# Four one-row openings per group of score blocks, separate banks for them, and one pair of score matmuls in row halves

**Profile.** How to read it: one execution, slowest core, us unless ns; L and a number is a source line. 1 busy time by engine, 2 the same in 40 slices (tenths; PEclk the granted TensorE clock), 3 DMA queues, 4 the chain that set the end, 5 groups by cost and what they waited for, 6 DMA issues and landing times.

```text
span 2537.9 us, 50244 instructions
## 1 busy us (share of the span) xinstructions
PE 2385.4 (94%) x12980; PEld 1696.7 (67%) x13092; DVE 1484.9 (59%) x3418; ACT 1040.4 (41%) x2131; POOL 1695.4 (67%) x1619
## 2 busy tenths in 40 slices
PE   7889998999899999999987999989998999999998
PEld 6667665766566666666866666657665766666667
DVE  5576645665466646664555665456645666466544
ACT  4334443443434444443433444434343444434433
POOL 5547785677667776776434577847785777667763
PEclk9999998999899999999999999989998999999989
DMA  4000000000000000000100000000000000000001
GB/s 129 0 1 2 1 1 2 1 1 2 2 1 2 1 1 1 1 1 1 50 18 1 1 1 2 1 2 1 1 1 2 2 1 1 1 1 1 1 1 33
DMA packets 11670, 17.86 MB, mean 7 GB/s; under 512 B 496, under 2 KB 10224, under 8 KB 11376
## 3 DMA queue, kind: packets, MB, share of 16 engines
q1 hardware_dynamic: 8448, 8.39, 1.0%
q0 software_dynamic: 1088, 3.67, 0.6%
q10 hardware_dynamic: 1840, 2.36, 0.3%
HBM read 10.22 MB, written 4.19 MB: 6 GB/s over the span
## 4 chain that ended last, share of the span: by engine, by line
PE 72%; issue 14%; POOL 7%; DVE 5%; DVEq 1%; ACT 0%; POOLq 0%; ACTq 0%
PE bank L990 18%; PE bank L975 17%; PE bank L973 11%; PE bank L963 9%; PE bank L938 6%; PE bank L1010 5%; POOL split L465 4%; PE bank L1002 2%; PE bank L949 2%; DVE attnT L797 2%; POOL work L508 1%; DVE recipT L788 1%; DVE recipT L792 1%; PE bank L876 0%; DVE bank L769 0%
## 5 line engine op out<-in xcount | busy, mean ns | idle before, releaser
L508 POOL TENSOR_TENSOR work<-work 128x512 f32<-128x512 f32 x960 | 1257.0, 1312 | 142.8 <-PE bank L1002 55.0
L622 ACT ACTIVATE work<-bank 128x512 f32<-128x512 f32 x1088 | 650.1, 599 | 854.2 <-PE bank L975 408.2
L975 PE MATMUL bank<-split 128*128 128x512 f32 x2176 | 684.4, 396 | 0.0
L766 DVE TENSOR_REDUCE chunk_max<-bank 128x1 f32<-128x512 f32 (+1 forms) x768 | 479.2, 641 | 257.7 <-PE bank L963 253.7
L990 PE MATMUL bank<-work,values 128*64 128x256 f32 x4352 | 529.2, 385 | 0.3 <-ACT work L622 0.3
L973 PE MATMUL bank<-diag,ones_r 128*128 128x512 f32 x1088 | 492.6, 453 | 37.0 <-ACT values L582 12.5
L963 PE MATMUL bank<-split 128*128 128x512 f32 (+2 forms) x1280 | 456.6, 402 | 4.8 <-DVE chunk_max L769 4.6
L975 PEld LDWEIGHTS bank<-split 128*128 128x128 f32 x2176 | 412.6, 190 | 70.2
L990 PEld LDWEIGHTS bank<-work,values 128*64 128x64 f32 x4352 | 287.9, 136 | 198.5 <-issue 54.1
L484 POOL TENSOR_TENSOR rotated<-rope_a,rope_b 128x320 f32<-128x320 f32 x128 | 111.5, 871 | 368.2 <-DVE rope_b L756 367.9
L769 DVE CUSTOM_DVE_ANT_0 bank<-bank,causal 128x384 f32<-128x384 f32 (+3 forms) x512 | 283.6, 563 | 119.3 <-PE bank L963 111.0
(11 more groups left out here) (77 smaller groups left out, 2163.7 us busy)
## 6 DMA issues: line engine op xcount, KB each, us to landing
res<-in_L_attn_hidden_states SPq DMA_DIRECT2D x8, 512.0 KB, 3.7
out<-res SPq DMA_DIRECT2D x8, 512.0 KB, 2.9
wqkv<-in_L_attn_Wq POOLq DMA_DIRECT2D x2, 512.0 KB, 8.8
wout<-in_L_attn_Wo POOLq DMA_DIRECT2D x4, 256.0 KB, 11.1
work<-in_L_ffn_w_gate ACTq DMA_DIRECT2D x1, 768.0 KB, 4.9
work<-in_L_ffn_w_up ACTq DMA_DIRECT2D x1, 768.0 KB, 7.9
work<-in_L_ffn_w_down ACTq DMA_DIRECT2D x1, 768.0 KB, 11.8
cos_t<-rope_cos POOLq DMA_DIRECT2D x1, 512.0 KB, 13.8
```

What stands on the lines that cost most here:

```text
L508: nc.gpsimd.tensor_tensor(row_acc[:, u % 2, :], probsT[:, i % P_SLOTS, :], other, ALU.add).then_inc(added, 1)
L622: nc.scalar.activation(probsT[:, i % P_SLOTS, :], ring_bank[plan.bank(s)][:, :], ACT.Exp).then_inc(exp_done, 1)
L766: nc.vector.tensor_reduce(cell, src, AX_X, ALU.max).then_inc(ring_emptied["dve"], 1)
L975: last = nc.tensor.matmul(sb_, keys[:, part, j * P:(j + 1) * P], queries[:, :, u * P:(u + 1) * P], start=False, stop=(part == 1 and j < u))
```

**Old kernel.**

- time, median of 3 runs: 2539.44 us (2535.99 to 2539.64)
- time of the profiled execution: 2539.77 us
- its span: 2537.9 us
- mean granted TensorE clock: 0.972 of full speed
- TensorE matmul busy: 2385.4 us, 94% of the span
- GpSimd busy: 1695.4 us, 67%
- VectorE busy: 1484.9 us, 59%
- ScalarE busy: 1040.4 us, 41%
- chain of work that ended last, by engine: PE 72%, issue 14%, POOL 7%, DVE 5%

**Task.**

```python
x = hidden_states                                   # (2, 2048, 256), float32
x = x + 0.5 * ffn(layernorm(x), w_gate, w_up, w_down)   # int32 weights / 127, hidden 768, silu(gate) * up
x = x + attention(layernorm(x), Wq, Wk, Wv, Wo)         # 16 heads, 4 key/value heads, head size 64, RoPE
x = x + 0.5 * ffn(layernorm(x), w_gate, w_up, w_down)
# in attention, per key/value head with its 4 query heads:
scores = einsum('bkgqd,bkpd->bkgqp', qg, k) * 64 ** -0.5
scores = where(causal, scores, -1e30)
out = einsum('bkgqp,bkpd->bkgqd', softmax(scores), v)
```

**Modification.** The matmul with `diag` is done once for a query tile (step MINUS), and ScalarE copies its result, the negated maximum in every row, to SBUF (`minus_max`, 4 slots). At the head of each group a step ADD opens the banks of its 4 ST blocks with four matmuls of one row each, at rows 0, 32, 64 and 96. The 4 ST blocks own banks 0 to 3; everything else takes turns in banks 4 and 5. Right behind ADD, in groups that have such scores among their work, one pair of S matmuls is done at the head of the group, head h in rows 0 to 63 and head h + 1 in rows 64 to 127; the other S matmuls keep 128 rows. For that the layout of the staged queries changes (the high part of odd heads stands in the upper 64 columns). Scores are issued one tile further ahead (`S_AHEAD` 4) and earlier, their order is by pairs of heads, step Y of small tiles comes a group earlier, and the buffer `attn_raw` is gone, its copy going to `attnT` in place.

```diff
@@ constants
+SIDE = 2
-DIAG_SLOTS = 4
+MINUS_SLOTS = 4
-S_AHEAD = 3
+S_AHEAD = 4
@@ AttentionPlan.__init__
-            todo = [(h, c) for h in range(heads) for c in range(self.chunks(u))]
+            todo = [(2 * pair + a, c) for pair in range(heads // 2) for c in range(self.chunks(u)) for a in range(2)]
...
+                timed.append((max(self.start[u] - 6.5, 5.5), ("MINUS", u)))
...
-                    timed.append((GROUP * (g + 3) + 1.5, ("Y", u)))
+                    timed.append((GROUP * (g + 3 if u >= 5 else g + 2) + 1.5, ("Y", u)))
...
+                done = 0
+                if n > 0:
+                    self.steps.append(("ADD", g))
+                    for s in mine:
+                        other = ("S", s[1], s[2] + 1, s[3]) if s[0] == "S" and s[2] % 2 == 0 else None
+                        turned = which == "body" and ("K", max(s[1], 1)) in mine
+                        if other in mine and not turned:
+                            self.steps += [s, other]
+                            self.abreast.add(s)
+                            mine = [x for x in mine if x not in (s, other)]
+                            break
                 for i in range(n):
                     self.steps.append(("ST", GROUP * g + i))
                     if GROUP * g + i >= 2:
                         self.steps.append(("ACC", GROUP * g + i - 2))
-                    self.steps += mine[len(mine) * i // n:len(mine) * (i + 1) // n]
+                    put = len(mine) * (i + 1) // n
+                    self.steps += mine[done:put]
+                    done = max(done, put)
...
     def bank(self, s):
-        return self.place[s] % RING
+        if s[0] == "ST":
+            return s[1] % GROUP
+        return RING - self.side + self.place[s] % self.side
@@ ScalarE
+                    elif s[0] == "MINUS":
+                        act.wait_ge(ring_ready, count("ring", plan.ready_no[s]))
+                        nc.scalar.copy(minus_max[:, s[1] % MINUS_SLOTS, :], ring_bank[plan.bank(s)][:, :]).then_inc(ring_emptied["act"], 1)
@@ TensorE
+                        if s in plan.abreast:
+                            pair = [take_ring_bank(("S", u, h + a, c)) for a in range(2)]
+                            for a in range(2):
+                                rows = slice(a * DH, (a + 1) * DH)
+                                nc.tensor.matmul(pair[a][:, 0:n], queries[rows, h + a, u * P:(u + 1) * P],
+                                                 keys[rows, 0, k0:k0 + n], start=True, stop=True).then_inc(ring_ready, 1)
...
+                    elif s[0] == "MINUS":
+                        u = s[1]
+                        pe.wait_ge(diag_ready, count("diag", 0 if plan.blocks and u == S_AHEAD - 1 else plan.diag_no[u] + 1))
+                        nc.tensor.matmul(take_ring_bank(s)[:, :], ones_r[:, :], diag[:, :, :], start=True, stop=True).then_inc(ring_ready, 1)
+                    elif s[0] == "ADD":
...
+                        opened = [take_ring_bank(st) for st in these]
+                        for r, st in enumerate(these):
+                            row = slice(32 * r, 32 * r + 1)
+                            nc.tensor.matmul(opened[r][:, :], ones_r[row, :], minus_max[row, plan.blocks[st[1]][0] % MINUS_SLOTS, :],
+                                             start=True, stop=False)
                     elif s[0] == "ST":
...
-                        sb_ = take_ring_bank(s)[:, :]
-                        nc.tensor.matmul(sb_, ones_r[:, :], diag[:, u % DIAG_SLOTS, :, :], start=True, stop=False)
+                        sb_ = ring_bank[plan.bank(s)][:, :]
                         for part in range(2):
```

More of the change, by code:

```diff
@@ L82, in __init__ @@
         timed = []
+        self.abreast = set()
         def scores(u, lo, hi):
-            todo = [(h, c) for h in range(heads) for c in range(self.chunks(u))]
+            todo = [(2 * pair + a, c) for pair in range(heads // 2) for c in range(self.chunks(u)) for a in range(2)]
             for i, (h, c) in enumerate(todo):
@@ L101, in __init__ @@
                 scores(u, 22 + u, 22.9 + u)
+                if u < S_AHEAD - 1:
+                    timed.append((24.1 + u, ("MINUS", u)))
             timed.sort(key=lambda x: x[0])
@@ L104, in __init__ @@
         else:
+            timed.append((1.5, ("MINUS", S_AHEAD - 1)))
             for t in range(AHEAD, tiles):
-                a = self.start[t] - t - 4
+                a = self.start[t] - t - 8
                 tile(t, max(a - 12, 0), max(a - 7.5, 2.5), max(a - 3.5, 5))
             for u in range(S_AHEAD, tiles):
-                a = self.start[u] - u - 4
+                a = self.start[u] - u - 8
                 scores(u, max(a, 0), max(a + u, 2.5))
+                timed.append((max(self.start[u] - 6.5, 5.5), ("MINUS", u)))
             for u in range(tiles):
@@ L121, in __init__ @@
                 for u in range(S_AHEAD):
-                    scores(u, *[(end - 7, end - 5), (end - 3.5, end - 1.5), (end + 5, end + 6)][u])
+                    if u < S_AHEAD - 1:
+                        scores(u, end - 9.5 + 2.2 * u, end - 8 + 2.2 * u)
+                        timed.append((end - 6.6 + 2.2 * u, ("MINUS", u)))
+                    else:
+                        scores(u, end + 5, end + 6)
             timed.sort(key=lambda x: x[0])
@@ L161, in __init__ @@
         self.tile_no = {t: i for i, t in enumerate(projected)}
-        self.ring = [s for s in self.steps if s[0] in ("PROJ", "S", "Q", "K", "ST", "SUM", "Y")]
+        self.ring = [s for s in self.steps if s[0] in ("PROJ", "S", "Q", "K", "ST", "SUM", "Y", "MINUS")]
         self.ready_no = {s: i + 1 for i, s in enumerate(self.ring)}
-        self.places = self.ring + [None] * (-len(self.ring) % RING)
+        self.side = RING if which == "first" else SIDE
+        others = [s for s in self.ring if s[0] != "ST"]
+        self.places = others + [None] * (-len(others) % self.side)
+        for s in self.steps:
+            if s[0] == "MINUS" and self.blocks and s[1] != S_AHEAD - 1:
+                old = (s[1] - MINUS_SLOTS) % tiles
+                assert self.steps.index(s) > self.steps.index(("ADD", (self.start[old + 1] - 1) // GROUP))
         self.place = {s: i for i, s in enumerate(self.places) if s}
@@ L167, in __init__ @@
         for s in self.ring:
-            engine = "exp" if s[0] == "ST" else "act" if s[0] in ("PROJ", "Q", "K") else "dve"
+            engine = "exp" if s[0] == "ST" else "act" if s[0] in ("PROJ", "Q", "K", "MINUS") else "dve"
             count[engine] += 1
@@ L190, in occupant @@
     def occupant(self, e):
-        back = e - RING
+        back = e - SIDE
         while self.places[back] is None:
-            back -= RING
+            back -= SIDE
         engine, n = self.emptied[self.places[back]]
@@ L286, in macaron_block @@
         xn_first = sb("xn_first", [P, GT, D], F32)
-        diag = sb("diag", [P, DIAG_SLOTS, G, P], F32R)
+        diag = sb("diag", [P, G, P], F32R)
+        minus_max = sb("minus_max", [P, MINUS_SLOTS, G * P], F32R)
         rope_a = sb("rope_a", [P, RC], F32)
@@ L291, in macaron_block @@
         stage = sb("stage", [P, STAGE_SLOTS, G + 2, P], F32R)
-        attnT = sb("attnT", [P, 2, PAIRS * P], F32)
         recipT = sb("recipT", [P, PAIRS * P], F32)
@@ L299, in macaron_block @@
         chunk_max = sb("chunk_max", [P, 2, G, 4], F32)
-        attn_raw = sb("attn_raw", [P, 2, PAIRS * P], F32)
+        attnT = sb("attnT", [P, 2, PAIRS * P], F32)
         recip8 = sb("recip8", [P, 8], F32)
-        neg_max = sb("neg_max", [P, DIAG_SLOTS, G], F32)
+        neg_max = sb("neg_max", [P, G], F32)
         ident_r = sb("ident_r", [P, P], F32R)
@@ L369, in res_tile, with rounded_part, rest_part @@
             return res[:, bass.ds(first * D, n * D)]
+        def rounded_part(st):
+            flat = st[:, 0:G, :].rearrange("p (j a) (b d) -> p j (a b) d", a=2, b=2)
+            return flat[:, :, 0:4:3, :]
+        def rest_part(st):
+            flat = st[:, 0:G, :].rearrange("p (j a) (b d) -> p j (a b) d", a=2, b=2)
+            return flat[:, :, 1:3, :]
         def cast_weights(copy, i):
@@ L490, in attention @@
                         st = stage[:, t % STAGE_SLOTS, :, :]
-                        nc.gpsimd.tensor_tensor(st[:, 0:G, DH:P], rot[:, 0:G, :], st[:, 0:G, 0:DH].bitcast(F32),
-                                                ALU.subtract).then_inc(stage_lo, 1)
+                        nc.gpsimd.tensor_tensor(rest_part(st), rot[:, 0:G, :].rearrange("p (j a) d -> p j a d", a=2),
+                                                rounded_part(st).bitcast(F32), ALU.subtract).then_inc(stage_lo, 1)
                         for half in range(2):
@@ L592, in attention @@
                         act.wait_ge(ring_ready, count("ring", plan.ready_no["K", plan.slot_mate(t)] if i >= STAGE_SLOTS else 0))
-                        nc.scalar.copy(stage[:, t % STAGE_SLOTS, 0:G + 1, 0:DH], rot).then_inc(stage_hi, 1)
```

(62 more changed lines are left out.)

**Effect.** Run time went up by 13.0%.

The changed kernel takes 2868.85 us (median, 2865.41 to 2870.47), the kernel before 2539.2 us over the same runs: the ratio is 1.130 (95% interval 1.128 to 1.132). It is 330 us slower.

The account below looks back on a forecast made before the run. TensorE was taken to bound the attention passes: 250 - 122 - 29 + 20, about 119 us off its queue, less 54 us of bank waits, leaves about 65 us: 2475 us, 2395 to 2560 in 8 of 10 cases.

Parts of the forecast that it names:

- 119 us saved on TensorE's queue: TensorE's queue: 250 us of openings removed, 122 us of one-row openings and 29 us of diagonal matmuls added, 20 us pair saving.
- 54 us of waits: TensorE waiting for banks as all other matmuls share two: 0.2 us a group, with GpSimd's limit priced within it.
- the price of two banks: Non-block matmuls sharing two banks: a full reduction holds one 0.64 us on VectorE, taken as 0.2 us a group, 54 us.
- the bad case of the prediction: Two banks cost 0.7 us a group: 190 us comes back against 119 saved, ending near 2610 us; slower given 0.22.
- The saving of the openings: Block openings on TensorE: 1088 removed at 0.23 us, 250 us; 272 groups of four one-row matmuls added, about 0.45 us each, 122 us.
- The pair: Two score matmuls in row halves at a group's head: about 0.1 us saved in perhaps 200 groups, 20 us.
- GpSimd: Additions take 5.25 us a group, limiting some groups with few fillers; priced within the 54 us loss.
- the adverse case: Two banks at 0.7 us a group end near 2610 us, the more so if pauses lower the granted clock; slower given 0.22.

**Why the prediction was wrong.**

**What it said.** 2475 us, from 119 us saved on TensorE's queue less 54 us of waits. Measured: 2868.85 us, 330 us slower than before: the division of the banks cost 290 us, and the openings, put at a net saving, cost another 39 us.

**The step that failed: the price of two banks.** The prediction took "0.2 us a group, 54 us" for all other matmuls sharing two banks. Measured, dividing the banks into 4 and 2 with nothing else but a harmless new order took 2827 us against 2537 us: 290 us over 272 groups (4 blocks each), 1.07 us a group, five times the term. This is the main cause of the outcome. With one bank moved over (3 for the blocks and 3 for the rest) the time fell to 2591 us. Even the bad case of the prediction, 0.7 us a group, was too small.

**Why the term was so small.** It priced a bank by one reduction, 0.64 us on VectorE. But a bank is held from the first write to the end of the last read, and both readers work through queues in order. In the trace of after, a projection held its bank for 2.76 us (matmuls, two VectorE products, a ScalarE copy), and a pair of scores held its first bank for 1.8 and 2.4 us in two places, the second time since VectorE had the row sums' chain of 2.05 us ahead of it. With the reductions cut to 64 columns (0.22 us instead of 0.64 us for a full one), the gap between the two kernels shrank only from 330 to 221 us: the time cut from the reading that the prediction priced is a third of the loss. Beside its blocks a group has about seven other steps that need a bank (240 in 34 groups) and lasted 7.9 us before; so each of two banks would have to serve a new one every 2 x 7.9 / 7.1 = 2.2 us, and in the rows they were held for 1.8 to 2.8 us. With a ring of 6 the same order took 2537 us; that VectorE and ScalarE then catch up during the value matmuls of 1.95 us is argued from the rows, not isolated. The Trainium skill, TensorEngine Tiling (Array Packing), section PSUM Bottleneck, says that after a 4x speedup of TensorE by tiling the copies out of PSUM may become the bottleneck. Here the wait for emptied banks came without any row division, by the split of the banks (2827 us), and it was not for want of throughput: VectorE is only 52% busy.

**The saving of the openings: the price of one was right, the net saving did not come.** Four one-row openings were put at 0.45 us; they measure 0.44 us to the next start, against 0.92 us for four full ones, and in the group with no other work the whole 0.49 us is won (4.84 to 4.35 us). The net saving of 99 us for openings less diagonal matmuls did not come: with the openings added to the divided banks the kernel went from 2827 to 2866 us, 39 us slower. The 19 groups of a pass without a MINUS step (the one diagonal matmul of a query tile, whose result ScalarE copies out) got 5.0 us shorter, the 15 with one 9.9 us longer. The prediction priced MINUS by its 0.23 us on TensorE, not as one more holder of a scarce bank between a VectorE and a ScalarE step; its matmuls alone wait 42.8 us. The mean clock fell as well, from 0.963 to 0.952, worth at most 33 of the 39 us. Which of the two carries how much stays open.

**The pair.** The two score matmuls in row halves were put at 0.1 us saved in about 200 groups, 20 us. To the next start it takes 0.43 us, where two scores of 128 rows at this place take 0.57 us; but the two matmuls of the block behind it take 0.58 instead of 0.47 us, which leaves 0.03 us. Without the row halves the kernel takes 2866 us instead of 2869: nothing. The second change of row division eats the overlap. The Trainium skill, TensorEngine Tiling (Array Packing), section Key Properties, says that a change of the tiling mode drains the engine. The trace agrees: 0.43 to 0.44 us from the first matmul of one division to the first of the next, against 0.23 us between matmuls within one.

**GpSimd.** It was feared as a limit for groups with little other work. It was not one: its share fell from 67% to 59%, and the group without other work was 0.49 us shorter.

**The clock.** It was named in the adverse case only. The mean granted clock was 0.950, against 0.972 before. With its two levels of 1.2 and 2.4 GHz that is 2 x 0.050 x 2867.5 = 287 us spent at the lower one, against 142 us before, which is worth at most 72 us of full-speed work. After shows it at the head of a pass, behind waits:

```profile
759.98 2.07 PE L1078 MATMUL bank<-wout,attnT 128*128 x4 [0.42 <-DVE chunk_max L814]
765.63 0.80 PE L1035 MATMUL bank<-minus_max,ones_r 1*128 1x512 f32 x4 [3.58 <-issue]
766.36 0.69 PE L1013 MATMUL bank<-split 64*128 64x384 f32 x2
766.98 1.22 PE L1043 MATMUL bank<-split 128*128 128x512 f32 x2
```

The openings take 0.80 instead of 0.51 us there, and the granted clock of 740 to 800 us is 0.86. It goes with the waits: with the banks divided 3 and 3 the mean clock is back at 0.972. So up to 72 of the 330 us may come by way of it; no run held the clock apart.

**What to carry to other kernels.**

Price a PSUM bank (a piece of the memory that TensorE writes to) by how long it is held, from the first write to the last read including everything ahead in the reader's queue, and divide by the number of banks; do not price it by the reader's instruction. A shared ring lets one kind of work lag while another runs; fixed shares take that away even when VectorE and ScalarE have time to spare (2537 us shared, 2591 us with 3 and 3, 2827 us with 4 and 2). An extra small matmul that saves columns elsewhere may cost more than it saves if it needs one of the scarce banks and stands between two other engines.

**What the runs showed of the hardware.**

- Row parts run side by side: four matmuls of one row and 512 columns, into four banks, took 0.51 us together, hardly more than one matmul of 128 rows and 512 columns behind a stop (0.50 us).
- Two score matmuls in row halves were worth 0.03 us: they took 0.43 us to the next start instead of 0.57 us, and the two matmuls behind this change of the row division took 0.58 us instead of 0.47 us.
- A "busy" TensorE hides waits: with the same TensorE work, dividing the banks raised its listed busy time from 2387.8 to 2491.0 us, of which the lower clock explains at most 44 us.
